# First attention of a decoder: value products with turned output, and reciprocal denominators sent through memory

**Profile.** How to read it: one execution, slowest core, us unless ns; L and a number is a source line. 1 busy time by engine, 2 the same in 40 slices (tenths; PEclk the granted TensorE clock), 3 DMA queues, 4 the chain that set the end, 5 groups by cost and what they waited for, 6 DMA issues and landing times.

```text
span 1442.9 us, 30485 instructions
## 1 busy us (share of the span) xinstructions
PE 1370.5 (95%) x12020; PEld 958.9 (66%) x12020; DVE 737.8 (51%) x1785; ACT 513.8 (36%) x1004; POOL 286.0 (20%) x380
## 2 busy tenths in 40 slices
PE   6999999998999999899998999999998999999984
PEld 5888888884566665556664475756657677777753
DVE  5565555555566665277752121110203555778855
ACT  1211111121555555356654223131211544444431
POOL 2000000101111111488734000000002001234421
PEclk9999999998899999999999999999999999999995
DMA  6200000001222220012100100000000000000001
GB/s 203 58 17 0 1 1 1 1 1 34 47 57 58 54 62 13 2 44 71 65 18 7 55 0 0 1 0 0 0 0 1 3 3 6 16 16 13 16 3 51
DMA packets 35983, 36.02 MB, mean 25 GB/s; under 512 B 11696, under 2 KB 32544, under 8 KB 35856
## 3 DMA queue, kind: packets, MB, share of 16 engines
q1 hardware_dynamic: 35856, 34.23, 9.2%
HBM read 31.61 MB, written 1.86 MB: 23 GB/s over the span
## 4 chain that ended last, share of the span: by engine, by line
PE 67%; ACT 3%; issue 2%; DVE 2%; POOL 2%; DVEq 0%; SPq 0%; DMA 0%; ACTq 0%; POOLq 0%
PE banks L269 32%; PE banks L701 7%; PE banks L685 4%; PE banks L838 3%; PE banks L782 3%; PE banks L795 3%; PE banks L262 3%; PE banks L833 3%; PE banks L776 2%; PE banks L717 2%; ACT area L1219 2%; PE banks L823 2%; ACT area L1278 1%; POOL area L1080 1%; PE banks L759 1%
## 5 line engine op out<-in xcount | busy, mean ns | idle before, releaser
L1539 DVE TENSOR_REDUCE Y_room<-banks 112x2 f32<-112x750 f32 x128 | 115.5, 936 | 90.1 <-PE banks L685 90.1
L1615 DVE TENSOR_REDUCE area<-banks 112x8 f32<-112x896 f32 x96 | 100.2, 1086 | 78.8 <-PE banks L782 78.8
L1219 ACT ACTIVATE area<-banks,Y_room 125x896 f32<-125x896 f32 x96 | 96.7, 1007 | 94.3 <-PE banks L701 94.3
L1278 ACT ACTIVATE area<-banks 112x896 f32<-112x896 f32 x96 | 82.8, 914 | 120.9 <-PE banks L838 120.9
L262 PE MATMUL banks<-cst,area 112*128 112x112 f32 x576 | 90.6, 275 | 33.9 <-DVE area L1821 15.1
L269 PE MATMUL banks<-room,area 128*112 128x256 f32 (+1 forms) x384 | 120.3, 463 | 0.7 <-ACT area L1151 0.7
L262 PEld LDWEIGHTS banks<-cst,area 112*128 112x128 f32 x576 | 65.3, 146 | 78.6 <-issue 57.4
L1755 DVE SCALAR_TENSOR_TENSOR X<-banks,area,X 112x192 f32 (+1 forms) x64 | 26.5, 417 | 160.0 <-PE banks L269 160.0
L701 PE MATMUL banks<-room,area 64*125 64x224 f32 x768 | 101.7, 384 | 5.2 <-ACT area L1219 3.7
L1334 ACT ACTIVATE room<-banks 128x448 f32<-128x448 f32 x72 | 39.2, 544 | 181.9 <-PE banks L269 181.9
L269 PE MATMUL banks<-area,room 128*128 128x224 f32 x512 | 100.0, 357 | 2.0 <-ACT area L1171 2.0
(11 more groups left out here) (230 smaller groups left out, 2435.7 us busy)
## 6 DMA issues: line engine op xcount, KB each, us to landing
Y_room<-in_ctx SPq DMA_DIRECT2D x16, 375.0 KB
area<-in_ctxT SPq DMA_DIRECT2D x64, 93.8 KB
l<-in_l SPq DMA_DIRECT2D x2, 1024.0 KB, 6.2
room<-in_ctxT SPq DMA_DIRECT2D x16, 112.0 KB, 2.2
out<-X SPq DMA_DIRECT2D x16, 112.0 KB, 1.9
X<-in_x SPq DMA_DIRECT2D x1, 1568.0 KB, 17.4
room<-in_Wq SPq DMA_DIRECT2D x1, 1024.0 KB, 5.1
room<-in_Wk SPq DMA_DIRECT2D x1, 1024.0 KB, 8.0
```

What stands on the lines that cost most here:

```text
L1219: a_.activation(b_pT[g][:, c, :, :], banks[0:KC, 4:6, 0:QN], ACT.Exp, bias=b_bias[v][:, c:c + 1]).then_inc(Bs["ex"].sem, 1)
L1278: a_.activation(c_pT[:, i * 8 * S:(i + 1) * 8 * S].rearrange("p (j n) -> p j n", j=2), banks[0:S, 2 + 2 * i:4 + 2 * i, 0:4 * S], ACT.Exp). ...
L1539: v_.tensor_reduce(b_nb[u][:, 4 * a + k:4 * a + k + H + 1:H], banks[0:S, 2 * a:2 * a + 2, 0:SC], AX_X, ALU.max, negate=True).then_inc(Bs[" ...
L1615: v_.tensor_reduce(c_nb[:, 8 * i:8 * i + 8].rearrange("q (j n) -> q j n", j=2), banks[0:S, 2 + 2 * i:4 + 2 * i, 0:4 * S].rearrange("q j (n ...
```

**Old kernel.**

| what | value |
|---|---|
| time, median of 3 runs | 1442.25 us (1441.92 to 1448.07) |
| the profiled execution's own time | 1444.86 us |
| its span | 1442.9 us |
| PE busy | 1370.5 us (95%) |
| PEld (weight load) busy | 958.9 us (66%) |
| DVE busy | 737.8 us (51%) |
| ACT busy | 513.8 us (36%) |
| POOL busy | 286.0 us (20%) |
| mean granted TensorE clock | 0.974 |

**Reference program.**

```python
x = x + _L0_attn_ref(_layernorm(x, axis=-1), Wq, bq, Wk, bk, Wv, bv, Wo, bo)   # x: (16, 112, 256)
x = x + _L0_xattn_ref(_layernorm(x, axis=-1), ctx_1024, ctx_1024, mask, W_out)
...
def _L0_attn_ref(x, Wq, bq, Wk, bk, Wv, bv, Wo, bo):      # H, D = 16, 64; EPS = 1e-6
    Q, K = phi(x @ Wq + bq), phi(x @ Wk + bk)             # phi = elu + 1
    V = x @ Wv + bv
    def step(carry, qkv):                                 # causal linear attention over the 112 rows
        KV = KV + einsum('bhd,bhe->bhde', ki, vi); Ks = Ks + ki
        num = einsum('bhd,bhde->bhe', qi, KV); den = einsum('bhd,bhd->bh', qi, Ks)
        return (KV, Ks), num / (den[..., None] + EPS)
    ...
    return out.reshape(bs, n, H * D) @ Wo + bo
```

**Modification.** The operands of the value product change places: the values of a head (112x64) are stationary and the masked scores move, so the numerators come out with head features on the partitions, two heads side by side in the two column halves. The eight transposes and ScalarE's copies are gone. The denominators come from 16 further products with a one-hot block of ones, in four column quarters, added up in bank 6. VectorE adds 1e-6 and takes the reciprocal on all 128 partitions, SyncE stores the tile to memory and reads it back, spread over 64 partitions for each half, and VectorE multiplies straight from PSUM into the operand of the output projection. The order of the work in a pair changes so that other products lie between the denominators and the output projection, and the last batches' end is interleaved with the start of phase B, with more bf16 filler products.

```diff
+            def reciprocals(b):                      # SyncE
+                sp.wait_ge(A["rd"].sem, A["rd"].at(b + 1))
+                sp.dma_start(den_scratch, a_rd).then_inc(A["sc"].sem, 16)
+                sp.wait_ge(A["sc"].sem, 16 * (b + 1))
+                sp.wait_ge(A["nm"].sem, A["nm"].at(2 * b))
+                rows = den_scratch.rearrange("(r c) s -> r c s", r=4)
+                for e in range(2):
+                    src = rows[:, 2 * e:2 * e + 2, :].rearrange("r c s -> r (c s)").partition_broadcast(LD)
+                    sp.dma_start(a_bc[LD * e:LD * e + LD, :].rearrange("p (r n) -> p r n", r=4), src).then_inc(A["bc"].sem, 16)
...
+            reciprocals(0)
             for n in range(2):
                 values(n, n)
             sp.wait_ge(pre["bx"].sem, 1)
             for n in range(2):
                 context(n, n)
+            for b in range(1, B):
+                reciprocals(b)
             sp.wait_ge(pre["ctx2"].sem, 1)
...
+            def weighted_a(b):                       # TensorE
...
+                for c in range(4):
+                    for r in range(4):
+                        h = 4 * r + 2 * (c % 2) + c // 2
+                        last = T3.matmul(pb[6][32 * r:32 * r + 32, 0:S], a_one[:, 32 * c:32 * c + 32], a_at[:, h * S:(h + 1) * S],
+                                         start=(c == 0), stop=(c == 3), tile_position=(0, 32 * r))
+                last.then_inc(A["ds"].sem, 1)
+                for m in range(8):
+                    for e in range(2):
+                        h = 2 * m + e
+                        last = T3.matmul(pb[4 + m // 4][LD * e:LD * e + LD, (m % 4) * S:(m % 4 + 1) * S], a_v[:, h, :],
+                                         a_at[:, h * S:(h + 1) * S], start=True, stop=True, tile_position=(0, LD * e))
+                last.then_inc(A["nd"].sem, 1)
...
-                    for h in range(H):
-                        n = h // 6
-                        o = (h - NUM[n][0]) * (LD + 1)
-                        last = T3.matmul(pb[4 + n][0:S, o:o + LD + 1], a_at[:, h * S:(h + 1) * S], a_v[:, h, :],
-                                         start=True, stop=True)
...
-                    for g in range(2):
-                        transposes(a_o[:, g * 512:(g + 1) * 512], S, 4, pb[4 + g]).then_inc(A["ot"].sem, 1)
...
                 if p == 0:
                     normed(0)
...
+                pe.wait_ge(A["xte"].sem, A["xte"].at(p + 1))
+                for g in range(4):
+                    project(wq0, g, 2 * g)
                 if p > 0:
-                    turned_a(2 * p - 1)
...
+                    output_a(2 * p - 2)
+                    weighted_a(2 * p - 1)
+                for g in range(4):
+                    project(wk0, 4 + g, 2 * g)
+                scores(0, 0)
+                values(0)
...
+                scores(0, 1)
...
+                if p > 0:
+                    output_a(2 * p - 1)
+                weighted_a(2 * p)
+                scores(1, 0)
+                values(1)
+                if p + 1 < B // 2:
+                    normed(p + 1)
+                scores(1, 1)
...
+            keep_busy(0, 8)
+            output_a(B - 2)
+            weighted_a(B - 1)
+            pe.wait_ge(A["xu"].sem, A["xu"].at(B - 1))
+            phase_b(-1, 3, -1)
+            keep_busy(0, 12)
+            pe.wait_ge(Bs["qs"].sem, Bs["qs"].at(1))
+            output_a(B - 1)
+            keep_busy(0, 4)
             pe.wait_ge(A["xu"].sem, A["xu"].at(B))
-            keep_busy(5, 4)
...
-                    a_.activation(a_oT[:, g * 4 * S:(g + 1) * 4 * S], pb[4 + g][:, 0:4 * S], ACT.Copy).then_inc(A["oe"].sem, 1)
...
+            def denominators(b):                     # VectorE
+                dve.wait_ge(A["ds"].sem, A["ds"].at(b + 1))
+                v_.tensor_scalar(a_den, pb[6][:, 0:S], 1e-6, None, ALU.add).then_inc(A["den"].sem, 1)
+                dve.wait_ge(A["den"].sem, A["den"].at(b + 1))
+                v_.reciprocal(a_rd, a_den).then_inc(A["rd"].sem, 1)
+
+            def normalised(b):
+                dve.wait_ge(A["bc"].sem, 32 * (b + 1))
+                dve.wait_ge(A["nd"].sem, A["nd"].at(b + 1))
+                dve.wait_ge(A["wd"].sem, A["wd"].at(b))
+                for n in range(2):
+                    c = slice(n * 4 * S, (n + 1) * 4 * S)
+                    v_.tensor_tensor(a_oT[:, c], pb[4 + n][:, 0:4 * S], a_bc[:, c], ALU.mult).then_inc(A["nm"].sem, 1)
...
                 for g in range(8):
+                    if p > 0 and g == 2:
+                        normalised(2 * p - 2)
+                    if p > 0 and g == 4:
+                        phi_of(3)
+                        residual_a(2 * p - 2)
+                        denominators(2 * p - 1)
                     z_of(g)
...
                 v_of(0, 1)
+                if p > 0:
+                    normalised(2 * p - 1)
                 masked(0, 2)
                 masked(0, 3)
...
                 if p > 0:
                     residual_a(2 * p - 1)
-                if more:
-                    normed(2 * p + 2)
-                normalised(2 * p)
+                denominators(2 * p)
```

More of the change, by code:

```diff
@@ L212, in take @@
             return a.rearrange(pattern, **dims) if pattern else a
+        den_scratch = nc.dram_tensor("den_scratch", (P, S), F32, kind="Internal").ap()
         mask_scratch = nc.dram_tensor("mask_scratch", (B, SC), F32, kind="Internal").ap()
@@ L217, in decoder_kernel @@
         pre = sems("pre", "ones top masks bias1 ctx2 pad scale m1 av rowbias scratch tern enc kn bx b6 cv")
-        A = sems("A", "mv pc xn xb xt xte pg pj ex ph sg sm nd chain den nm ot oe wd xu")
+        A = sems("A", "mv pc xn xb xt xte pg pj ex ph sg sm ds nd chain den rd sc bc nm wd xu")
         Bs = sems("B", "vr xq qs ue ut sg nb mt me mr st ex pv den nm ot oe kt ke cp0 cp1 cp2 cp3 cv0 cv1")
@@ L227, in decoder_kernel @@
         G = sems("G", "sq pc xf xt xte lt ls lg le xy chain wt")
-        M = sems("M", "up ev h1 t dn acc")
+        M = sems("M", "up ev dn acc")
+        M["t"], M["h1"] = Counter(A["sc"].sem, 16 * B), Counter(A["bc"].sem, 32 * B)
         Fs = sems("F", "am sm sh cl sf mm st xt xte")
@@ L279, in decoder_kernel @@
         a_z, a_e = take(P, 2 * 4 * S, "p (g n) -> p g n", g=2), take(P, 2 * 4 * S, "p (g n) -> p g n", g=2)
-        a_v = take(S, H * (LD + 1), "p (h e) -> p h e", h=H)
+        a_v = take(S, LW, "p (h e) -> p h e", h=H)
         a_at = take(S, H * S)
-        a_o = take(S, LW)
         a_oT = take(P, 8 * S)
-        a_den = take(S, 32)
+        a_den, a_rd = take(P, S), take(P, S)
+        a_bc = take(P, 8 * S)
+        a_one = take(S, 4 * 32)
         assert top[0] <= B_OWN + 2 * QUAD * SCP
-        NUM = [(0, 6), (6, 12), (12, 16)]
         top[0] = 0
@@ L495, in _, with output_a @@
             T3 = nc.tensor
+            def weighted_a(b):
+                pe.wait_ge(A["sm"].sem, A["sm"].at(4 * b + 4))
+                pe.wait_ge(A["nm"].sem, A["nm"].at(2 * b))
+                pe.wait_ge(A["pj"].sem, A["pj"].at(12 * (b // 2) + 10 + 2 * (b % 2)))
+                if b == 0:
+                    pe.wait_ge(pre["av"].sem, 2)
+                for c in range(4):
[10 more added lines that the diff above has]
+                last.then_inc(A["nd"].sem, 1)
+            def output_a(b):
+                pe.wait_ge(A["nm"].sem, A["nm"].at(2 * b + 2))
+                pe.wait_ge(A["xu"].sem, A["xu"].at(b))
+                pe.wait_ge(A["xte"].sem, A["xte"].at(min(b // 2 + 2, B // 2)))
+                if b == 0:
+                    pe.wait_ge(ld["a3"].sem, 16)
+                products(pb[7][0:S, 0:D], [a_oT[:, m * S:(m + 1) * S] for m in range(8)],
+                         [wo0[:, m, :] for m in range(8)]).then_inc(A["wd"].sem, 1)
             def phase_a(p):
@@ L529, in scores @@
                                 last.then_inc(A["sg"].sem, 1)
[L531 to L536, removed]
-                    for h in range(H):
-                        n = h // 6
-                        o = (h - NUM[n][0]) * (LD + 1)
-                        last = T3.matmul(pb[4 + n][0:S, o:o + LD + 1], a_at[:, h * S:(h + 1) * S], a_v[:, h, :],
-                                         start=True, stop=True)
[L542 to L551, removed]
-                    for g in range(2):
-                        transposes(a_o[:, g * 512:(g + 1) * 512], S, 4, pb[4 + g]).then_inc(A["ot"].sem, 1)
[L555 to L561, removed]
                 def normed(p):
                     pe.wait_ge(A["xn"].sem, A["xn"].at(2 * p + 2))
-                    pe.wait_ge(A["pj"].sem, A["pj"].at(12 * p))
+                    pe.wait_ge(A["xu"].sem, A["xu"].at(2 * p - 2))
                     for i in range(2):
-                        last = transposes(a_xn[i], S, KT, pb[0][:, i * KT * S:(i + 1) * KT * S])
+                        last = transposes(a_xn[i], S, KT, pb[7][:, i * KT * S:(i + 1) * KT * S])
                     last.then_inc(A["xt"].sem, 1)
@@ L571, in phase_a @@
```

(83 more changed lines are left out.)

**Effect.** The edit cost 0.72% of the run time.

| | before | after |
|---|---|---|
| time, median | 1442.49 us (7 runs, 1441.92 to 1448.07) | 1454.04 us (7 runs, 1451.44 to 1455.00) |
| span of the profiled execution | 1442.9 us | 1452.6 us |
| PE busy | 1370.5 us (95%) | 1357.7 us (93%) |
| PEld busy | 958.9 us | 936.0 us |
| ACT busy | 513.8 us | 497.6 us |

The kernel became slower: ratio 1.0072, 95% interval 1.0058 to 1.0086, where 1425 us was forecast.

What follows compares the result with a forecast made beforehand. The prediction took TensorE to bound the kernel in the middle of phase A: 1442 us, less 19 us of cheaper products over 16 batches, plus 2 us at the last batch, gives 1425 us, 8 times in 10 between 1414 and 1436.

Steps and rivals of the forecast that it cites:

- TensorE bounds the stage, and the products get cheaper: Mid phase A, TensorE busy 40.00 of 40 us; 4.3 us of work goes, 3.1 comes, net 1.2 us a batch, 19 for 16.
- Over 10 us, enough to hide it: TensorE work between denominators and first use, over 10 us, was to hide the memory round trip of 6 to 7 us.
- About 2 us of loss: At the last batch less work lies between; about 2 us lost, net of the transposes and copies that are gone.
- The rival of the forecast: Round trip takes some 13 us, holding projections up 2 to 3 us a batch; 1463 us; slower by over 0.5%: 0.07.

**Why the prediction was wrong.**

**TensorE bounds the stage, and the products get cheaper: right.** The forecast had each batch 1.2 us cheaper (4.3 us of old products and transposes against 3.1 us of new products), 2.4 us in a pair. In the trace after, the denominators take 0.9 us and the value products 1.7 us from start to start, 2.6 us together. The page TensorEngine Tiling (Array Packing) of the Trainium skill, section When to Use Tiling, proposes this exchange of operands with column tiling where the moving side has 64 columns or fewer. The trace agrees: two heads side by side take 28.1 us / 128 = 0.22 us where one took 0.207 us. A pair of batches fell from 38.69 us to 37.22 us only, because TensorE now waited 0.9 us in each pair for VectorE. With that wait taken out the pair fell to 36.28 us, 2.41 us less than before. That this is the forecast's 2.4 us is in part luck: from start to start the old work took 4.0 us a batch and not 4.3 (the row its transposes were read from held 44 others), the new 2.6 us and not 3.1, which makes 2.9 us in a pair, and 0.45 us of it went to the other products of the pair in their new order.

**"Over 10 us, enough to hide it": this step failed.** The forecast set the length of the round trip through memory, 6 to 7 us, against over 10 us of TensorE work behind the denominators, and concluded that the trip would be hidden. The length was about right: at the last batch, with SyncE's queue free, 7.1 us passed from VectorE's first operation on the denominators to its normalisation (1.2 us of it on VectorE, where 0.7 was forecast). But the forecast did not ask when SyncE could issue the store. SyncE issues in program order, and ahead of the first store stood a wait for the mask tile, over at 44.46 us, and then a store, four weight loads, a load of norm weights, 16 loads of under 0.1 KB and the gate load, issued from 44.46 to 55.2 us. The reciprocals were ready at about 37 us, their store left at 55.27 us, 18 us late (7.4 us by the wait for the mask, 10.8 us by the issues), VectorE waited 14.61 us and TensorE 14 us. TensorE's clock fell to the lower level during the wait (granted clock 0.81 from 52 to 56 us, then 0.50) and came back at 68 us, so the first 5 us of work behind the stall ran at half. This is the main cause of the slower kernel: with nothing but SyncE's order changed, so that each store left as soon as its data was there, the kernel took 1438.35 us instead of 1454.04 (1443.43 us before the change, on that chip), and the stretch from batch 0 to batch 2 37.22 us instead of 53.86. Moving only the 17 smallest loads behind the first store cut VectorE's first wait to 8.09 us, so 6.5 us of it was the time of those issues; but the next round trip then stood behind those loads and behind 1.5 MB of context loads and waited 5.98 us, and nothing was won (1458.81 us, one run).

The page DMA: Bandwidth & Descriptors of the Trainium skill, section Issuing engines are not separate DMA queues, says that the sequencer's time to start a DMA is usually small relative to the DMA itself. For one load here it was the smaller part: 0.42 us to issue, against 1.5 to 2.2 us until it landed (medians of two groups of eight). In sum it was not small: the landings overlapped and the issues did not, and 16 such loads took 7.4 us to issue.

**The wait inside each pair: missed.** The forecast looked for new waits on the memory trip alone. The wait came from VectorE's own order: the normalisation of the odd batch stood behind two additions of the value bias, which need TensorE's value projections, and TensorE had only 1.0 us of scores left to do meanwhile. With store and reads removed altogether the pair stayed at 37.22 us, so the trip had no part in it. With the loads spread and the normalisation put ahead of the two additions a pair took 36.28 us, and the kernel 1429.78 us, 8.6 us less than with the loads spread alone; 6.2 us of this is the wait in the pairs, and the rest came at the last batch.

**"About 2 us of loss" at the last batch: too low.** From batch 14 to the first scores of phase B, the cross-attention, the changed kernel took 30.92 us, 3.7 us more than before, although the stretch held cheaper products. With store and reads removed it took 24.82 us, so the trip cost 6.1 us here. TensorE stood idle for 2.9 us in spite of 17 filler products, and the last output projection then met the half clock, 6.6 us instead of 3.7.

**The rival of the forecast** (1463 us, a trip of 13 us stalling each batch) missed the pattern: the stall came once, not in each batch.

**Not explained: 4 us in the later phases.** From the first scores of phase B to the end the kernel took 1106.1 us before, 1110.1 us after, and 1109.4 to 1111.8 us in the four altered kernels, so this is not a trace of the stall. Start times of the same VectorE operations in both kernels place it: up to 720 us the changed kernel is 0.6 us quicker in this part, and then it loses 1.6 us by 769 us, 1.3 us at about 1113 to 1122 us and 1.6 us at about 1407 to 1414 us. At each place its granted clock stood at the lower level for longer than at the same work before (0.50 from 1113 to 1119 us after; before, 0.50 from 1105.5 to 1108.5 us and 1.00 from 1109 to 1112 us). What brings these dips was not tried, and one profiled execution of each kernel stands behind them.

**The sum.** The forecast had 17 us less than before, and the profiled executions have 9.7 us more, nearly 27 us apart. The stall makes 16.6 us of this, the wait in seven pairs 6.6 us, the last batch about 4 us and the later phases 4 us. Against them stand 4.5 us of delays that the kernel before had in its first two pairs and the changed kernel had not, 3.3 us of them with a granted clock of 0.50 from 37 to 43.5 us. The forecast had not counted on them, so they hid a part of its miss.

**What to carry to other kernels.**

A round trip through memory has two lengths: that of the transfer, and the time until its issuing engine gets to it. Before putting one inside a stage, list what that engine has ahead of it in program order, with 0.4 to 0.5 us for each simple issue and about 1 us for a strided context load (four in 4.53 us), and what bytes are in flight; loads that nobody needs soon go behind or between the trips. When products are taken out of a stage bound by TensorE, look again at each short stretch between two of its waits, since another engine's fixed order can become the limit, as two additions did here for 1 us a pair. And a one-time stall of TensorE can be paid twice, once idle and once at the lower clock: here 14 us, then 2.6 us.

**What the runs showed of the hardware.**

- A load of under 0.1 KB took SyncE 0.42 us to issue, 0.46 us with the gap, about as long as a weight load of 256 KB (0.43 to 0.47 us).
- A store of 56 KB took 1.6 us until its reader could be issued with the queue empty in most trips and up to 3.0 us in a few, 3.6 us with 1 MB of weights in flight, 5.3 us after the change and 8.9 us in the run with the small loads moved, both behind context loads.
- Float32 products with 112 moving columns: 0.22 us for two in column halves, 0.24 us for four in column quarters (15.6 us for 64 quadruples), 0.26 us for two in row halves.
- Idle stretches of 2.92 and 2.94 us at the last batch had different effects on the clock: after the first it was 0.50, after the second 1.00 (the kernel with the loads spread, without and with the normalisation first). Windows of the two, in that order:

```profile
316.00:320.00 4.00, 1.08 (x4) 0.82 (x4) 1.16 (x2) 0.00 (x0) 0.00 (x0) 0.78 0.16 35
320.00:324.00 4.00, 4.00 (x11) 2.96 (x10) 0.00 (x0) 0.00 (x0) 0.00 (x0) 0.50 0.01 4
```

```profile
308.00:312.00 4.00, 1.60 (x9) 0.83 (x7) 0.72 (x2) 0.00 (x0) 0.00 (x0) 1.00 0.43 115
312.00:316.00 4.00, 3.47 (x16) 2.88 (x17) 0.43 (x1) 0.00 (x0) 0.00 (x0) 1.00 0.01 4
```
